# Scattering full 160-byte rows into source order, and attention without gathers

### What is the reference?

```python
# edges are sorted by dst; src is random
# layer 0: weighted sum over incoming edges
agg = segment_sum(edge_weight[:, None] * x[src], dst)
x = layernorm(x + relu(agg @ W + b))
# layer 1: attention, softmax and sum over the edges of one src
hp = einsum('nf,hfo->hno', x, w)                  # 4 heads
e = leaky_relu(a_src[:, src] + a_dst[:, dst] + fc_b, 0.2)
e = exp(e - segment_max(e.T, src).T[:, src])
att = e / segment_sum(e.T, src).T[:, src]
agg = segment_sum(att[:, :, None] * hp[:, dst, :], src)
x = layernorm(x + agg.mean(axis=0) + bias)
# layer 2: two hops of a normalised sum; layer 3: a convolution with
# weights made from edge_weight and edge_attr_3; both sum over dst
```

### What was edited?

The far side of an edge is no longer fetched in source order. After the first update, a new stage walks the edges in destination order, where the 128 nodes of a group's bin lie together in `far_rows` in SBUF. It loads the group's local node numbers broadcast to all partitions, compares them with the partition number into a transposed one-hot (VectorE), and multiplies it with the bin's 40 columns (TensorE, four products). ScalarE copies the product into a row, beside the edge's source node, and GpSimd scatters four times 128 rows of 160 bytes to their places in source order; entries past the end of a piece go to rows of their own behind the table. The first update runs alone, ahead of that stage, and no longer stores `far_rows` to DRAM. Attention loads each group of 512 rows with one contiguous DMA and uses them in place of the gathered ones. The weighted sum saves local node numbers and places to DRAM for the new stage. The rest of the diff, left out here, is the tail rows in `pack_edges`, the source copy in `order_by_dst`, and attention's use of the new rows.

```diff
--- before.py
+++ after.py
-BY_SRC = 2
 FAR = 40
+SRC_AT = F + 1 + HEADS
+TRASH = EDGES + GROUP
...
-def order_by_src(nc, k, rows):
+def first_update(nc, k):
...
-        m = scatter_memory(nc, k, ctx, BY_SRC, "src")
         vector, tensor, scalar = first_update_parts(nc, k, ctx)
         block = ctx.enter_context(nc.Block())
-
-        @block.sync
-        def _(sp):
-            stage_rows(sp, k, m, rows)
-
-        @block.gpsimd
-        def _(pool):
-            write_rows(pool, m, k.edges_by_src)
...
+                sp.wait_ge(local_kept, i + 1)
+                sp.dma_start(k.local_dram[bass.ds(i * DEEP, DEEP), :].rearrange("g (p j) -> p g j", p=P),
+                             k.local[:, bass.ds(i * (DEEP * PER), DEEP * PER)].rearrange(
+                                 "p (g j) -> p g j", j=PER)).then_inc(local_saved, 16)
...
+            sp.wait_ge(places_ready, 1)
+            sp.dma_start(k.place_dram[0:EDGES].rearrange("(p t) -> p t", p=P), q.place[:]).then_inc(places_saved, 16)
             sp.wait_ge(weight_saved, 16 * PASSES)
+            sp.wait_ge(local_saved, 16 * PASSES)
+            sp.wait_ge(places_saved, 16)
...
+def push_rows(nc, k):
+
+    with stage(nc, k) as ctx:
+        def sb(n, shape, count, dt=F32):
+            return [ctx.enter_context(nc.sbuf_tensor(f"push_{n}{s}", shape, dt)) for s in range(count)]
+
+        def sem(n, count):
+            return [k.sem(f"push_{n}{s}") for s in range(count)]
+
+        def nth(i, s):
+            return i * (DEEP // SLOTS) + s // SLOTS
+
+        place = sb("place", [P, PER], DEEP)
+        moved = sb("moved", [P, PER], DEEP)
+        index = sb("index", [P, PER], DEEP, I32)
+        row = sb("row", [P, PER, FAR], DEEP)
+        line = sb("line", [P, GROUP], SLOTS)
+        turned = sb("turned", [P, P, PER], SLOTS)
+        off_centre = sb("off_centre", [P, PASSES * DEEP * PER], 1)[0]
+        trash, node = sb("trash", [P, DEEP, PER], 1)[0], sb("node", [P, 1], 1)[0]
+        near = ctx.enter_context(nc.psum_tensor("push_near", [P, SLOTS, 512], F32))
+        node_ps = ctx.enter_context(nc.psum_tensor("push_node", [P, 512], F32))[:, 0:1]
+        place_in, index_ready, row_ready, written = (sem(n, DEEP) for n in (
+            "place_in", "index_ready", "row_ready", "written"))
+        line_in, turned_ready, near_ready, near_copied = (sem(n, SLOTS) for n in (
+            "line_in", "turned_ready", "near_ready", "near_copied"))
+        numbered, cleared, begun, line_begun, own = (sem(n, 1)[0] for n in (
+            "numbered", "cleared", "begun", "line_begun", "vector_steps"))
+        block = ctx.enter_context(nc.Block())
+        entry = k.entry["by_dst"]
+
+        @block.sync
+        def _(sp):
+            def one_turn(i, again):
+                at = values(nc, mybir.EngineType.SP, entry[0:1, 0, :], i * (DEEP * HALVES), DEEP * HALVES, EDGES)
+                sp.sem_clear(line_begun)
+                for s in range(DEEP):
+                    b = s % SLOTS
+                    if again or s >= SLOTS:
+                        sp.wait_ge(turned_ready[b], nth(i, s))
+                        if again:
+                            sp.wait_ge(index_ready[s], i)
+                        sp.sem_inc(line_begun, 1)
+                    sp.dma_start(line[b][:].unsqueeze(1), k.local_dram[
+                        bass.ds(i * DEEP + s, 1), :].partition_broadcast(P)).then_inc(line_in[b], 16)
+                    for h in range(HALVES):
+                        sp.dma_start(place[s][:, h * COLUMNS:(h + 1) * COLUMNS],
+                                     k.place_dram[bass.ds(at[s * HALVES + h], PIECE)].rearrange(
+                                         "(p j) -> p j", p=P)).then_inc(place_in[s], 16)
+
+            all_turns(sp, one_turn)
+
+        @block.gpsimd
+        def _(pool):
+            pool.iota(trash[:], pattern=[[GROUP, DEEP], [1, PER]], base=TRASH, channel_multiplier=PER,
+                      allow_small_or_imprecise_dtypes=True).then_inc(numbered, 1)
+            pool.iota(node[:], pattern=[[1, 1]], base=0, channel_multiplier=1,
+                      allow_small_or_imprecise_dtypes=True).then_inc(numbered, 1)
+            with loop(pool, 0, PASSES) as i:
+                pool.sem_clear(begun)
+                for s in range(DEEP):
+                    pool.wait_ge(index_ready[s], i + 1)
+                    pool.wait_ge(near_copied[s % SLOTS], nth(i, s) + 1)
+                    pool.wait_ge(row_ready[s], i + 1)
+                    pool.sem_inc(begun, 1)
+                    for j in range(PER):
+                        pool.indirect_dma_start(
+                            k.rows_by_src, bass.IndirectOffsetOnAxis(ap=index[s][:, j:j + 1], axis=0),
+                            row[s][:, j, :], None).then_inc(written[s], 16)
+            for s in range(DEEP):
+                pool.wait_ge(written[s], PASSES * (16 * PER))
+
+        @block.vector
+        def _(dve):
+            steps = Steps(dve, own)
+            for s in range(DEEP):
+                dve.memset(row[s][:], 0.0).then_inc(cleared, 1)
+            dve.wait_ge(numbered, 2)
+            steps.step(dve.tensor_copy(node_ps, node[:]))
+            steps.step(dve.tensor_scalar(off_centre[:], k.local[:], (P - 1) / 2, None, ALU.subtract))
+            steps.wait()
+            steps.step(dve.tensor_tensor(off_centre[:], off_centre[:], off_centre[:], ALU.mult))
+            steps.wait()
+
+            def one_turn(i, again):
+                steps.restart()
+                for s in range(DEEP):
+                    b = s % SLOTS
+                    dve.wait_ge(place_in[s], (i + 1) * (16 * HALVES))
+                    n_moved = steps.step(dve.tensor_tensor(place[s][:], place[s][:], trash[:, s, :], ALU.subtract))
+                    dve.wait_ge(line_in[b], (nth(i, s) + 1) * 16)
+                    if again or s >= SLOTS:
+                        dve.wait_ge(near_ready[b], nth(i, s))
+                    dve.tensor_tensor(turned[b][:].rearrange("n p j -> n (p j)"), line[b][:],
+                                      node_ps.broadcast_to([P, GROUP]), ALU.is_equal).then_inc(turned_ready[b], 1)
+                    steps.wait(n_moved)
+                    n_moved = steps.step(dve.scalar_tensor_tensor(
+                        moved[s][:], off_centre[:, group_columns(i, s)], (P / 2) ** 2, place[s][:], ALU.is_lt, ALU.mult))
+                    if again:
+                        dve.wait_ge(written[s], i * (16 * PER))
+                    steps.wait(n_moved)
+                    dve.tensor_tensor(index[s][:], moved[s][:], trash[:, s, :], ALU.add).then_inc(index_ready[s], 1)
+
+            all_turns(dve, one_turn)
+
+        @block.tensor
+        def _(pe):
+            def one_turn(i, again):
+                at = values(nc, mybir.EngineType.PE, entry[0:1, 1, :], i * (DEEP * HALVES), DEEP * HALVES, BINS - 1)
+                for s in range(DEEP):
+                    b = s % SLOTS
+                    pe.wait_ge(turned_ready[b], nth(i, s) + 1)
+                    if again or s >= SLOTS:
+                        pe.wait_ge(near_copied[b], nth(i, s))
+                    for j in range(PER):
+                        last = pe.matmul(near[:, b, j * FAR:(j + 1) * FAR], turned[b][:, :, j],
+                                         k.far_rows[:].rearrange("p b w -> p (b w)")[
+                                             :, bass.ds(at[s * HALVES + j // COLUMNS] * FAR, FAR)],
+                                         start=True, stop=True)
+                    last.then_inc(near_ready[b], 1)
+
+            all_turns(pe, one_turn)
+
+        @block.scalar
+        def _(act):
+            act.wait_ge(cleared, DEEP)
+
+            def one_turn(i, again):
+                for s in range(DEEP):
+                    b = s % SLOTS
+                    if again:
+                        act.wait_ge(written[s], i * (16 * PER))
+                    act.copy(row[s][:, :, SRC_AT], k.source[:, group_columns(i, s)]).then_inc(row_ready[s], 1)
+                    act.wait_ge(near_ready[b], nth(i, s) + 1)
+                    act.copy(row[s][:, :, 0:SRC_AT], near[:, b, 0:PER * FAR].rearrange("p (j w) -> p j w", w=FAR)[
+                        :, :, 0:SRC_AT]).then_inc(near_copied[b], 1)
+
+            all_turns(act, one_turn)
...
         def load_rows(sp):
             for s in range(SRC_DEEP):
-                sp.sem_inc(rows_free[s], 1)
+                sp.sem_inc(far_free[s], 1)
             with loop(sp, 0, SRC_PASSES) as i:
                 at = values(nc, mybir.EngineType.SP, entry[0:1, 0, :], i * SRC_DEEP, SRC_DEEP, EDGES)
                 for s in range(SRC_DEEP):
-                    sp.wait_ge(rows_free[s], i + 1)
-                    sp.dma_start(rows[s][:], k.edges_by_src[bass.ds(at[s], GROUP), :].rearrange(
-                        "(p j) w -> p j w", p=P)).then_inc(rows_in[s], 16)
-
-        def gather_far(pool):
-            for s in range(SRC_DEEP):
```

(84 more changed lines are left out.)

### What does the profiler show before the change?

How to read it: one execution, slowest core, us unless ns; L and a number is a source line. 1 busy time by engine, 2 the same in 40 slices (tenths; PEclk the granted TensorE clock), 3 DMA queues, 4 the chain that set the end, 5 groups by cost and what they waited for, 6 DMA issues and landing times. The chain is left out here.

```text
span 31081.8 us, 264458 instructions
## 1 busy us (share of the span) xinstructions
PE 12922.9 (42%) x58515; PEld 12265.1 (39%) x58516; DVE 10939.7 (35%) x23548; ACT 5388.0 (17%) x16357; POOL 20670.2 (67%) x20804
## 2 busy tenths in 40 slices
PE   1333333000001666555633333333333338888887
PEld 1333232000001555555533333333333337777777
DVE  1477311000001333333321111111111129999999
ACT  6311222000000111111100000000000015555554
POOL 2677666777776555556646666656666657777776
PEclk8555555555555666666655555555555558888888
DMA  1111113000000111111310000020000032222223
GB/s 40 15 14 14 14 14 14 6 2 4 2 2 5 13 13 13 13 13 13 13 11 12 12 12 12 12 13 12 12 12 12 12 22 50 50 50 50 50 50 47
DMA packets 1562937, 579.41 MB, mean 19 GB/s; under 512 B 1234673, under 2 KB 1453906, under 8 KB 1561941
## 3 DMA queue, kind: packets, MB, share of 16 engines
q0 software_dynamic: 638624, 390.09, 11.5%
q1 hardware_dynamic: 910992, 185.89, 3.2%
q10 hardware_dynamic: 13222, 2.49, 0.1%
HBM read 543.05 MB, written 28.98 MB: 18 GB/s over the span
## 5 line engine op out<-in xcount | busy, mean ns | idle before, releaser
L945 POOL DMA_INDIRECT hop_far<-hop_rows,hop_index x6656 | 6279.2, 943 | 3479.2 <-issue 2361.4
L981 PE MATMUL hop_total<-hop_far,hop_hot 128*128 128x32 f32 x13312 | 3142.8, 374 | 6370.8 <-issue 3632.5
L981 PEld LDWEIGHTS hop_total<-hop_far,hop_hot 128*128 128x128 f32 x13312 | 3102.1, 321 | 6412.9 <-issue 6411.5
L1323 POOL DMA_INDIRECT att_far<-far_rows,att_rows x3520 | 3452.4, 981 | 2358.3 <-issue 2277.1
L750 POOL DMA_INDIRECT weighted_far<-in_x_dram,weighted_rows x3328 | 3405.4, 1023 | 1996.4 <-issue 1004.7
L535 POOL DMA_INDIRECT edges_by_src<-src_row,src_index x3125 | 3308.1, 1059 | 1108.1 <-issue 1056.2
L960 DVE TENSOR_TENSOR hop_hot<-hop_iota,local_of_edge 128x512 f32<-128x512 f32 x1664 | 1098.5, 687 | 8351.6 <-remote 5672.0
L1947 POOL DMA_INDIRECT conv_far<-conv_rows x3328 | 3169.5, 952 | 1054.1 <-issue 818.5
L2055 PE MATMUL conv_radial_a<-radial,conv_hidden 128*128 128x256 f32 x6656 | 2898.9, 524 | 798.0 <-DVE conv_products_b L2174 651.5
L834 PE MATMUL weighted_total<-weighted_message,weighted_hot 128*128 128x33 f32 x6656 | 1568.6, 399 | 3392.6 <-issue 1785.2
L1644 PE MATMUL att_masked_ps<-ident,att_b_hot 128*128 128x128 f32 x3520 | 876.5, 396 | 4986.3 <-DVE att_b_hot L1544 4209.1
(11 more groups left out here) (239 smaller groups left out, 18695.1 us busy)
## 6 DMA issues: line engine op xcount, KB each, us to landing
hop_far<-hop_rows,hop_index POOLq DMA_INDIRECT x6656
conv_weights<-weight_by_group SPq DMA_DIRECT2D x832, 128.0 KB
att_far<-far_rows,att_rows POOLq DMA_INDIRECT x3520
weighted_far<-in_x_dram,weighted_rows POOLq DMA_INDIRECT x3328
conv_far<-conv_rows POOLq DMA_INDIRECT x3328
edges_by_src<-src_row,src_index POOLq DMA_INDIRECT x3125
weighted_rows<-edges_by_dst SPq DMA_DIRECT2D x1664, 8.0 KB
conv_rows<-edges_by_dst SPq DMA_DIRECT2D x1664, 8.0 KB
```

The costliest lines, as they stand in the source:

```text
L945: pool.indirect_dma_start(far[s][:, j, :], None, table, bass.IndirectOffsetOnAxis(ap=index[s][:, j:j + 1], axis=0)).then_inc(gathered[s], 16)
L981: last = pe.matmul(total[:].rearrange("p n c -> p (n c)")[:, bass.ds(at[s * HALVES + j // COLUMNS] * F, F)], hot[s][:, j, :], far[s][:, j, ...
L1323: pool.indirect_dma_start(far[s][:, j, :], None, k.far_dram, bass.IndirectOffsetOnAxis(ap=rows[s][:, j, 0:1].bitcast(I32), axis=0)).then_i ...
```

### How fast was the old version?

| what | us |
|---|---|
| median of 3 runs | 31076.17 |
| lowest, highest | 31070.07, 31076.54 |
| the profiled execution's own time | 31083.81 |
| its span, first to last instruction | 31081.8 |
| GpSimd busy in the span | 20670.2 |
| TensorE matmul busy | 12922.9 |
| VectorE busy | 10939.7 |
| ScalarE busy | 5388.0 |

### What was expected?

GpSimd was taken to pace the scatter, and a VectorE-TensorE loop with stalls from indirect DMAs to pace attention. Scatter +0.35, first update +0.35 and attention -1.9 sum to -1.2 ms: 29,900 us, between 29,200 and 30,700.

### Faster or slower?

| | before | after |
|---|---|---|
| median of 8 runs, us | 31073.12 | 29653.29 |
| lowest, highest | 31056.63, 31096.04 | 29623.29, 29668.43 |
| span of the profiled execution | 31081.8 | 29621.9 |
| mean granted clock of TensorE | 0.594 | 0.612 |

The account below looks back on a forecast made before the run.

Parts of the forecast that it names:

- a loop from score to score: Attention: VectorE and TensorE form a loop, 5.25 us a step without a stall, 11.6 us for the step with one.
- the price of gathers for the other engines: Attention: stalls come from indirect DMAs, as gathered data had been read already; without stalls at most 4.6 ms.
- the time of a group without stalls: Attention: denser matmuls raise the granted clock part of the time, about 4.3 us a group; 3.9 ms with loop overhead.
- The rival in the prediction: Attention: stalls not caused by gathers, stays at 5.8 ms; scatter and first update cost 0.7 ms; 31,800 us; slower 0.12.
- another rival: Attention, stated for the idle-gathers run: it waited for GpSimd's supply, so stays 3.6 to 3.8 ms; kernel about 30.4 ms.
- The first update: First update, now alone: two projections of 141 us each, with norm and bound, an estimated 0.35 ms more.
- The scatter: Scatter into source order, paced by GpSimd: 3328 scatters at 1.41 us each, 4.75 ms, 0.35 ms more.
- the products would hide: New scatter stage: one-hot, four products and copies take under 4 us of any engine in 5.6 us, so they hide.

### Why was the prediction right, and where its terms were off?

The change made the kernel 1.42 ms faster (31073.12 to 29653.29 us), where 1.2 ms was forecast. The main cause is that attention no longer has indirect DMAs running beside it: while they ran, TensorE's semaphores rose late (VectorE then waited over 1 us in 265 of 865 groups, after the change in none), and attention is a loop that goes through TensorE twice in every group. Attention's gathers put back into the new kernel, with nobody waiting for them, made attention 5855 us again, from 3628 us (5797 us in the old kernel); the old kernel with its gathers left out took 3619 us there.

- The forecast said that attention was a loop from score to score, of 5.25 us without a stall at the clock of that stretch, and that its stalls were the price of gathers for the other engines rather than a wait for data. That was right. Of the 2168 us saved in attention, 1484 us are idle time of TensorE and 684 us shorter matmuls (busy 3421 to 2737 us, at a granted clock of 0.62 and then 0.79). The late starts of VectorE and ScalarE sum to 1613 us, enough for that idle time. The forecast had 1.2 and 0.7 ms, and 3.9 ms for the stage in place of 3.63 ms. The term that was mis-sized is the time of a group without stalls: 4.3 us and loop overhead, an estimate from one step of 5.25 us at the lower clock (granted 0.50), where a group took 4.12 us with all overhead, and steps took 3.34 us where the granted clock was 1.00.
- The rival in the prediction, stalls that have nothing to do with gathers and a kernel of 31,800 us, is refuted by both: the new kernel with idle gathers took 5855 us in attention, the old one without gathers 3619 us. So is another rival, that attention had waited for its rows: with the idle gathers all rows came by contiguous loads, and the stalls were there.
- The first update was to cost 0.35 ms once it stood alone, an estimate from a projection without scatters beside it; 247 us were added. Beside the scatter it had been slow in the same way. The timeline of the old kernel (start, duration, instruction, idle before) has ScalarE take up seven transposes 15.5 us after their end, and VectorE 14 matmuls 34 us after theirs, while TensorE followed ScalarE at once:

```profile
5717.92 1.67 PE L1016 MATMUL dense_turned_ps<-ident,dense_staged 128*32 128x128 f32 x7 [38.34 <-issue]
5735.14 0.89 ACT L1027 COPY dense_turned<-dense_turned_ps 32x896 f32<-32x896 f32 x1 [58.80 <-DMA weighted_rows<-edges_by_dst]
...
5736.09 3.19 PE L1020 MATMUL dense_out<-w,dense_turned 32*128 32x32 f32 x14 [16.49 <-ACT dense_turned L1027]
5773.64 0.39 DVE L1131 TENSOR_TENSOR update<-dense_out,b 128x224 f32<-128x224 f32 x1 [55.83 <-DMA weighted_rows<-edges_by_dst]
```

- The scatter was forecast at 4.75 ms, by keeping the old 1.41 us for each of 3328; it took 4.87 ms, 0.50 ms more than before and not 0.35 ms. That it came so near is in part luck: two errors nearly cancel. The wide rows did not slow the DMA itself (957 ns each, where it was 1059 ns for 8 bytes), and from one scatter to the next took 1.26 us, 4.20 ms in all. But GpSimd paused: 179 pauses of over 1 us added 0.67 ms. In 165 of them, 697 us long, it waited at the start of a group for ScalarE's copy, which came 12 to 30 us after the modelled end of the group's product; in 161 of these ScalarE had begun that run of copies within 0.1 us of the rise of TensorE's semaphore. The timeline (start, duration, instruction, idle before) shows one: TensorE's last product before it started at 7992.41 and was over by 7994.5, ScalarE copied three groups' products together from 8001.65, and only then did GpSimd go on.

```profile
7992.41 2.08 PE L1097 MATMUL push_near<-far_rows_sb,push_turned 128*128 x8 [8.30 <-issue]
...
7997.48 0.96 POOL L1048 DMA_INDIRECT rows_by_src<-push_row,push_index  x1 [0.30 <-issue]
8001.65 0.29 ACT L1116 COPY push_row<-push_near 128x148 f32<-128x148 f32 x1 [13.69 <-remote]
...
8002.74 0.95 POOL L1048 DMA_INDIRECT rows_by_src<-push_row,push_index  x1 [4.30 <-issue]
```

That the new stage meets the stalls that the old attention had, since it too has TensorE's products beside indirect DMAs, is what the forecast left out: it said that the products would hide, and by busy time they do. The three misses, 0.27 ms more saved in attention, 0.15 ms more paid in the scatter and 0.10 ms less paid for the first update, make up the difference between 1.2 and 1.42 ms. How much the pauses of the scatter would shrink without TensorE in its chain was not tried.

### What carries over to other kernels?

Where a stage has a chain through TensorE with little slack, suspect an indirect DMA beside it as a cost to that chain, whoever waits for the data: here 1.7 us in every group of four gathers, and more by the clock that fell with the idle time. It is not so in every stage. In the convolution of the kernel after, from 24.2 to 29.4 ms, GpSimd issued 3150 gathers too, but never more than four in a row, and only 3 of 1091 recorded rises of TensorE's semaphores came over 1 us after the modelled end. In the old attention it issued 11 in a row at the median, and up to 20 (in a row: less than 0.5 us between two). Whether the long runs are what matters was not tried; the two stages differ in other ways.

Before rewriting such a stage, issue the same DMAs into memory that nobody reads, and leave them out; the two runs bracket what moving them is worth. Moving the DMAs to another stage that has TensorE in its chain can move a part of the stalls with them.

### What did the runs show of the hardware?

- With indirect DMAs running, TensorE's semaphores rose late: by up to 11.5 us in the old attention, and VectorE took up products 34 us after their modelled end beside the scatter with the first update. In attention the waiting engines started within 0.06 us of the rise, and VectorE's signals reached TensorE within 0.06 us. Without them, in the new attention, every recorded rise of TensorE's semaphores (2617) came within 0.02 us of the modelled end. TensorE's ends are modelled, so whether its results or only its signals were late stays open.
- Plain loads of the same rows, in more and smaller packets, did nothing of the kind (attention 3594 us). The Trainium skill, page "DMA: Bandwidth & Descriptors", section "SWDGE vs HWDGE vs iDMA", says that GpSimd computes the descriptors of its DMAs in software and keeps them in SBUF, and that plain DMAs of SyncE don't go that way. The two runs fit that boundary, but don't show which part of it matters.
- TensorE's clock was higher where it waited less: the same matmuls of one stage took 3421 us at a mean granted clock of 0.62, with 41% idle, and 2737 us at 0.79, with 25% idle.
